# Gated outputs: two buffers for o, the product with the root on two engines, rows turned one place ahead

**Profile.** How to read it: one execution, slowest core, us unless ns; L and a number is a source line. 1 busy time by engine, 2 the same in 40 slices (tenths; PEclk the granted TensorE clock), 3 DMA queues, 4 the chain that set the end, 5 groups by cost and what they waited for, 6 DMA issues and landing times. The chain is left out here.

```text
span 6294.5 us, 115375 instructions
## 1 busy us (share of the span) xinstructions
PE 4993.4 (79%) x33372; PEld 2672.5 (42%) x33372; DVE 4608.0 (73%) x7307; ACT 3510.4 (56%) x6232; POOL 3930.9 (62%) x3099
## 2 busy tenths in 40 slices
PE   5777777757777499986999999999999966667777
PEld 2333333335555233333444444444444434545554
DVE  7999999969898444445777777777777753368987
ACT  4555555523333266655777777777777754423333
POOL 4555555545554222226999999999999965545554
PEclk8889888988888699998999999999999987778888
DMA  0000000000000222222111111111111123300000
GB/s 14 7 7 7 7 6 7 5 16 10 13 10 10 77 73 86 86 87 77 30 29 37 32 31 29 31 40 30 29 30 39 30 55 84 77 18 13 10 13 7
DMA packets 564253, 205.05 MB, mean 33 GB/s; under 512 B 405880, under 2 KB 533050, under 8 KB 563514
## 3 DMA queue, kind: packets, MB, share of 16 engines
q1 hardware_dynamic: 561410, 194.55, 12.5%
q10 hardware_dynamic: 2304, 4.22, 0.2%
HBM read 110.51 MB, written 92.07 MB: 32 GB/s over the span
## 5 line engine op out<-in xcount | busy, mean ns | idle before, releaser
L1499 POOL TENSOR_TENSOR rc_faded<-rc_state,rc_dc 128x768 f32<-128x768 f32 (+1 forms) x2048 | 2128.3, 1060 | 140.6 <-ACT rc_state L1592 27.8
L1532 DVE TENSOR_TENSOR rc_arg<-rc_faded,rc_ps 128x768 f32<-128x768 f32 (+1 forms) x2048 | 1397.2, 682 | 598.8 <-PE rc_ps L1623 598.8
L1592 ACT ACTIVATE rc_state<-rc_arg 128x768 f32<-128x768 f32 (+1 forms) x2048 | 1177.9, 621 | 554.6 <-DVE rc_arg L1532 554.6
L292 POOL TENSOR_TENSOR ss_prod<-ss_state,ss_c_all 128x512 f32<-128x512 f32 x512 | 659.1, 1298 | 539.3 <-ACT ss_c_all L315 287.0
L1623 PE MATMUL rc_ps<-rc_delta,rc_kt 32*128 32x256 f32 x8192 | 735.3, 428 | 183.3 <-DVE rc_delta L1522 110.2
L680 POOL TENSOR_TENSOR f_pv<-f_s,f_v 128x2048 f32<-128x2048 f32 x128 | 576.1, 4501 | 249.6 <-ACT f_s L719 249.3
L1614 PE MATMUL rc_ps<-rc_state,rc_kq 128*32 128x256 f32 x8208 | 654.7, 391 | 0.5 <-ACT rc_state L1592 0.5
L945 PE MATMUL f_ps<-f_qk,f_ident 128*128 128x256 f32 x2048 | 567.2, 439 | 97.4 <-DVE f_qk L825 94.8
L389 DVE TENSOR_TENSOR_SCAN ss_state<-ss_dA,ss_ps 128x512 f32<-128x512 f32 x512 | 618.9, 1211 | 0.5
L483 PE MATMUL ss_ps<-ss_prod,ss_ident 128*128 128x512 f32 x1024 | 553.4, 671 | 0.0
L1632 PE MATMUL rc_ps<-rc_ident 128*128 128x128 f32 x3072 | 547.9, 301 | 0.0
(11 more groups left out here) (249 smaller groups left out, 8163.1 us busy)
## 6 DMA issues: line engine op xcount, KB each, us to landing
sq_d<-rc_delta SPq DMA_DIRECT2D x2048, 8.0 KB
rc_vc<-v_d SPq DMA_DIRECT2D x408, 64.0 KB, 2.3
v_d<-pr_parts SPq DMA_DIRECT2D x384, 64.0 KB
po_s<-sq_d SPq DMA_DIRECT2D x128, 128.0 KB, 3.3
rc_kc<-k_d SPq DMA_DIRECT2D x35, 256.0 KB, 2.6
rc_qc<-q_d SPq DMA_DIRECT2D x35, 256.0 KB, 2.9
rc_dc<-d_d SPq DMA_DIRECT2D x34, 256.0 KB, 3.3
f_xt<-x SPq DMA_DIRECT2D x32, 256.0 KB, 2.9
```

Source lines behind the costliest of these rows:

```text
L292: pool.tensor_tensor(prod[:, k % RP, :], state[:, k % RS, :], c_all[:, n % RC, :], ALU.mult).then_inc(prod_ready, 1)
L1499: pool.tensor_tensor(faded[:, h, c0:c1].rearrange("p (g v) -> p g v", v=RV), state[:, h, c0:c1].rearrange("p (g v) -> p g v", v=RV), bc(dc ...
L1532: nc.vector.tensor_tensor(arg[:, h, c0:c1].rearrange("p (b w) -> p b w", b=n), faded[:, h, c0:c1].rearrange("p (b w) -> p b w", b=n), ps[: ...
L1592: act.activation(state[:, h, COLS[p][0]:COLS[p][1]], arg[:, h, COLS[p][0]:COLS[p][1]], ACT.Tanh).then_inc(state_ready, 1)
```

**Timings so far.**

- time, median of 3: 6304.71 us (6299.03 to 6304.88)
- time of the profiled execution: 6296.61 us
- span of the profiled execution: 6294.5 us
- busy over the span: PE / DVE / ACT / POOL: 79% / 73% / 56% / 62%
- the stage, 5204 to 5500 us (296 us): PE / DVE / ACT / POOL busy: 205.76 / 113.97 / 137.18 / 157.41 us
- granted TensorE clock, over the span / 5204 to 5500 us: 0.905 / 0.72
- the 16 powers on GpSimd (L127), each: 7400 ns
- the 16 products y on GpSimd (L1746), each: 3620 ns

**Task.**

```python
out = Sq * (Sq * jax.nn.sigmoid(Sq))
...
gate = (x @ Wg.T).reshape(b, t, h, hv)
rms = jax.lax.rsqrt(jnp.mean(out * out, axis=-1, keepdims=True) + EPS_RMS)
out = out * rms * o_norm_w * jax.nn.sigmoid(gate)
y = out.reshape(b, t, h * hv) @ Wo.T
...
x = x + y
```

**Patch.**

`o` gets two buffers, taken in turn by batches. The product with the root is cut in two: VectorE multiplies the first two of the four blocks, a batch later than before in its order (behind the next batch's o), GpSimd the last two. TensorE waits for each half by a semaphore of its own, and turns the rows of block tb before it multiplies those of block tb - 1. `y_ready` starts at one, so that VectorE's wait for it is now for the batch before the last one. The change of declarations and of the square's operand (`o[:, mid.slot, ...]`) is left out.

```diff
+        ND = NT // 2
+        def scaled(eng, n, t0, t1):
+            return eng.tensor_tensor(y[:, n.slot, t0:t1, :].rearrange("p n (h v) -> p (n h) v", v=RV),
+                                     o[:, n.slot, t0:t1, :].rearrange("p n (h v) -> p (n h) v", v=RV),
+                                     bc(rms[:, t0:t1, :].rearrange("p n h -> p (n h)").unsqueeze(2), P, (t1 - t0) * RH, RV),
+                                     ALU.mult)
...
             pool.wait_ge(consts_ready, 1)
+            pool.sem_inc(y_ready, 1)
             def body(post, mid, pre):
                 if mid:
+                    if post:
+                        pool.wait_ge(y_ready, post.count() + 1)
                     pool.wait_ge(ss_ready, mid.count())
                     power(pool, rms[:, :, :], ssum[:, :, :], minus_half[:, :, :]).then_inc(rms_ready, 1)
                     pool.wait_ge(rms_ready, mid.count())
                     pool.wait_ge(oe_ready, mid.count())
-                    pool.tensor_tensor(y[:, mid.slot, :, :] ...
-                                       ALU.mult).then_inc(y_ready, 1)
+                    scaled(pool, mid, ND, NT).then_inc(y_ready, 1)
...
                     if post:
                         dve.wait_ge(y_ready, post.count())
-                    nc.vector.tensor_tensor(o[:, :, :], s[:, mid.slot, :, :], e[:, :, :], ALU.mult).then_inc(o_ready, 1)
+                    nc.vector.tensor_tensor(o[:, mid.slot, :, :], s[:, mid.slot, :, :], e[:, :, :], ALU.mult).then_inc(o_ready, 1)
+                if post:
+                    dve.wait_ge(rms_ready, post.count())
+                    dve.wait_ge(oe_ready, post.count())
+                    scaled(nc.vector, post, 0, ND).then_inc(y_first_ready, 1)
+                if mid:
                     dve.wait_ge(o2_ready, mid.count())
...
                 if post:
-                    pe.wait_ge(y_ready, post.count())
-                    for tb in range(NT):
-                        if tb >= 2:
-                            pe.wait_ge(oT_ready, post.count(NT, tb - 1))
-                        for c in range(NVT):
-                            last = nc.tensor.transpose(...)
-                        last.then_inc(oT_ps, 1)
-                        pe.wait_ge(oT_ready, post.count(NT, tb + 1))
-                        for c in range(NVT):
-                            last = nc.tensor.matmul(ps[:, WO + post.slot, tb * P:(tb + 1) * P], oT[:, tb % 2, ...
+                    for tb in range(NT + 1):
+                        if tb < NT:
+                            if tb == 0:
+                                pe.wait_ge(y_first_ready, post.count())
+                            if tb == ND:
+                                pe.wait_ge(y_ready, post.count() + 1)
+                            for c in range(NVT):
+                                last = nc.tensor.transpose(...)
+                            last.then_inc(oT_ps, 1)
+                        if tb > 0:
+                            pe.wait_ge(oT_ready, post.count(NT, tb))
+                            for c in range(NVT):
+                                last = nc.tensor.matmul(ps[:, WO + post.slot, (tb - 1) * P:tb * P], oT[:, (tb - 1) % 2, ...
```

More of the change, by code:

```diff
@@ L1691, in outputs @@
         s, e, o2 = sb("po_s", [P, 2, NT, VD]), sb("po_e", [P, NT, VD]), sb("po_o2", [P, NT, VD])
-        o, eg, y = sb("po_o", [P, NT, VD]), sb("po_eg", [P, NT, VD]), sb("po_y", [P, 2, NT, VD])
+        o, eg, y = sb("po_o", [P, 2, NT, VD]), sb("po_eg", [P, NT, VD]), sb("po_y", [P, 2, NT, VD])
         ssum, rms = sb("po_ssum", [P, NT, RH]), sb("po_rms", [P, NT, RH])
@@ L1700, in outputs @@
         o_ready, o2_ready, oe_ready, ss_ready, rms_ready, y_ready = sem("po_o_ready"), sem("po_o2_ready"), sem("po_oe_ready"), sem("po_ss_ready"), sem("po_rms_ready"), sem("po_y_ready")
+        y_first_ready = sem("po_y_first_ready")
         oT_ps, oT_ready, wo_ps, xn_ready, stored = sem("po_oT_ps"), sem("po_oT_ready"), sem("po_wo_ps"), sem("po_xn_ready"), sem("po_stored")
@@ L1745, in body @@
                     pool.wait_ge(oe_ready, mid.count())
-                    pool.tensor_tensor(y[:, mid.slot, :, :].rearrange("p n (h v) -> p (n h) v", v=RV),
-                                       o[:, :, :].rearrange("p n (h v) -> p (n h) v", v=RV),
-                                       bc(rms[:, :, :].rearrange("p n h -> p (n h)").unsqueeze(2), P, NT * RH, RV),
-                                       ALU.mult).then_inc(y_ready, 1)
+                    scaled(pool, mid, ND, NT).then_inc(y_ready, 1)
             pipelined(pool, body)
@@ L1764, in body @@
                     act.wait_ge(o_ready, mid.count())
-                    act.activation(o2[:, :, :], o[:, :, :], ACT.Square).then_inc(o2_ready, 1)
+                    act.activation(o2[:, :, :], o[:, mid.slot, :, :], ACT.Square).then_inc(o2_ready, 1)
                 if post:
@@ L1794, in body @@
                     dve.wait_ge(eg_ready, mid.count())
-                    nc.vector.tensor_tensor(o[:, :, :], o[:, :, :], eg[:, :, :], ALU.mult).then_inc(oe_ready, 1)
+                    nc.vector.tensor_tensor(o[:, mid.slot, :, :], o[:, mid.slot, :, :], eg[:, :, :], ALU.mult).then_inc(oe_ready, 1)
                     link.end()
@@ L1819, in body @@
                 if post:
-                    pe.wait_ge(y_ready, post.count())
-                    for tb in range(NT):
-                        if tb >= 2:
-                            pe.wait_ge(oT_ready, post.count(NT, tb - 1))
-                        for c in range(NVT):
-                            last = nc.tensor.transpose(ps[:, OT + tb % 2, c * P:(c + 1) * P],
-                                                       y[:, post.slot, tb, c * P:(c + 1) * P], ident[:, :])
-                        last.then_inc(oT_ps, 1)
-                        pe.wait_ge(oT_ready, post.count(NT, tb + 1))
-                        for c in range(NVT):
-                            last = nc.tensor.matmul(ps[:, WO + post.slot, tb * P:(tb + 1) * P], oT[:, tb % 2, c * P:(c + 1) * P],
-                                                    wo[:, c, :], start=(c == 0), stop=(c == NVT - 1))
+                    for tb in range(NT + 1):
[5 more added lines that the diff above has]
+                            for c in range(NVT):
+                                last = nc.tensor.transpose(ps[:, OT + tb % 2, c * P:(c + 1) * P],
+                                                           y[:, post.slot, tb, c * P:(c + 1) * P], ident[:, :])
+                            last.then_inc(oT_ps, 1)
+                        if tb > 0:
+                            pe.wait_ge(oT_ready, post.count(NT, tb))
+                            for c in range(NVT):
+                                last = nc.tensor.matmul(ps[:, WO + post.slot, (tb - 1) * P:tb * P], oT[:, (tb - 1) % 2, c * P:(c + 1) * P],
+                                                        wo[:, c, :], start=(c == 0), stop=(c == NVT - 1))
                     last.then_inc(wo_ps, 1)
```

**Outcome.** Faster: a run takes 1.5% less time than it did.

The changed kernel takes 6207.19 us (median of 4, 6204.97 to 6207.8) against 6304.41 us for the kernel before on the same chip: 97.2 us less, a ratio of 0.9847 with a 95% interval of 0.983 to 0.9864. Its profiled execution has a span of 6203.3 us, 91.2 us under the one of before.

What follows compares the result with a forecast made beforehand. PE with ScalarE was to bound each step: 14.1 us at the high clock, 21.6 us at the low, mixed about 16.1 us. Saving 63 us over 15 steps and some 4 us in the drain gave 6237 us, between 6195 and 6270.

Steps and rivals of the forecast that it cites:

- Two loops set the step before: Gated-output stage, 20.27 us a step: GpSimd's loop (17.99 us) sets it at TensorE's high clock, TensorE's four serial places at low.
- The second o takes VectorE's wait away, and half a product costs it 1.2 us: VectorE in the gated-output stage: its 3.08 us wait for the product goes, half a product adds about 1.2 us.
- The loop through GpSimd's power: GpSimd and VectorE per batch: power, half product and reduction make about 11 us, no longer setting the step.
- The copies hide behind products: TensorE in the gated-output stage: turning rows one place ahead hides ScalarE's copies behind products.
- 14.1 us a step at the high clock: TensorE with ScalarE: gates 3.60 us, about 4.7 us gap, four products of 1.16 us, two transpositions of 0.60 us.
- The gap behind the gates: TensorE, gates to first copy: about 4.7 us, a transposition of 0.60 us and a 4.09 us wait; it stays.
- the four products with two transpositions: TensorE's work behind the gap at the high clock: products of 1.16 us and transpositions of 0.60 us each.
- The mixture of clocks: TensorE runs at the high clock somewhat over half the time, giving a step of about 16.1 us.
- 15 steps of 16.1 us: Gated-output stage: each step falls by 4.2 us from 20.27 us, saving 63 us in 15 steps.
- Some 4 us in the drain: Drain of the gated-output stage: some 4 us saved besides the steps.
- The clock stays low all through, 21.6 us a step: Strongest way to slower: the gap keeps TensorE's clock low, ending near 6325 us; chance of slower 0.05.

**Why the prediction was right, and where its sizes were off.**

The forecast was 6237 us, within 6195 to 6270 us; measured were 6207.19 us. The direction was right, the gain of 97 us was half as large again as the forecast 67 us.

- **The main cause of the gain** is that the step of 20.27 us per batch fell to 14.92 us, which saves 80.3 us over 15 steps, and it took all three parts. With the rows turned ahead alone the step was 18.02 us and the kernel took 6260.6 us; with two buffers for o alone nothing measurable was gained (20.29 us, 6293.5 us against 6300.7 us); turning ahead and two buffers together, the product still whole on GpSimd, gave 16.78 us and 6236.7 us; the half product on VectorE took it to 14.92 us and 6207.2 us. With TensorE's order alone put back the changed kernel took 6256.5 us. The parts do not add: each takes a wait behind which the next one stands.
- **Two loops set the step before**, the one through GpSimd at TensorE's high clock and TensorE's four places in series at the low clock: right, with a loop left out. With the rows turned ahead alone the step was 18.02 us, where the rows before had shown 17.99 us between two powers at the high clock, and VectorE waited for the product in all 15 steps. With the second o alone TensorE's places set it, with 3.61 us a place at the low clock; the steps ran from 17.87 to 22.48 us. Even the shortest, with three of four places at the high level, gained next to nothing over 17.99 us: there o, held up by GpSimd's product (3.48 to 3.73 us for 2.29 us), and TensorE's places behind it are together as long as GpSimd's loop, which the forecast did not see.
- **The second o takes VectorE's wait away, and half a product costs it 1.2 us**: this step failed in part. The semaphore's wait went, but GpSimd's product and VectorE's o and half product do not run beside each other: with the product whole on GpSimd, o took 4031 ns in the mean instead of 2292 ns; in the changed kernel o took 2737 ns and the half product 1962 ns. Moving GpSimd's half to VectorE as well brought them back to 2295 and 1218 ns, the step to 13.53 us and the kernel to 6191.6 us. The long durations were on the path. The loop through GpSimd's power was forecast at about 11 us, too short to set the step. That holds where o starts first (at 5314.52 us; the power had ended 2.1 us before that o did). Where GpSimd's half starts first, it holds up o (3.38 us at 5330.29 us), and the power ahead of it counts after all.
- **The copies hide behind products**: right. In the changed kernel TensorE's products wait 0.7 us for them in the whole stage, against 92.3 us before.
- **14.1 us a step at the high clock: the term that was mis-sized**, by two errors that partly cancel. From the first gates of the loop to the last (5205.46 to 5402.93 us, 13 steps) a step of the changed kernel takes 15.19 us in the mean: 3.60 us of gates, 3.88 us in which TensorE waits for VectorE's half, and 7.71 us from the first transposition to the next gates. From that transposition to the end of the last product it is 7.87 us, against 6.11 us in the last batch, all of it at the high level; so the low level costs 1.76 us a step, and without it the step would be 13.4 us (an estimate from these rows). The gap behind the gates is then 5.2 us (3.88 us, and 1.34 us to the first product) instead of 4.7 us, and what fills it is TensorE's wait for VectorE's half and not ScalarE's copies; the four products with two transpositions take 4.6 us instead of 5.84 us, since they follow each other without a wait (two products in 2.01 us).
- **The mixture of clocks**, 2.0 us a step above 14.1 us to make 16.1 us: nearly right, 1.76 us by the estimate above. The forecast had the high clock in somewhat over half the time; the granted clock was 0.84 from 5220 to 5400 us, which between the levels 1.2 and 2.4 GHz is the high one in two thirds of the time. It fell mostly on the first transpositions and the first one or two products behind the gap. That share was a guess, and that its cost came out so near is luck in part.
- **15 steps of 16.1 us**: 241.5 us, measured 223.8 us. 0.9 us less in each of the steps above make most of that; about 3 us are the last step, 12.85 us from product to product, in which VectorE forms no further o. The forecast saving of 63 us became 80.3 us, 17 of the 30 us by which the time was missed.
- **Some 4 us in the drain**: too little. After the last product the kernel before still ran four places at the low clock; from that product's start to the last sum it took 18.4 us, the changed kernel 7.4 us: 11.0 us. That is 7 us more. The last 6 us lie between executions: the whole times differ by 97.2 us, the profiled spans by 91.2 us.
- **The clock stays low all through, 21.6 us a step**: did not come. The clock was low behind the gap, as in the kernel before, but back within a product or two. Why it came back so soon is not shown: TensorE's old order, put back with its waits of 0.69 us between the places, also had the high level again behind the first product, at a granted clock of 0.87.

**What to carry to other kernels.**

A second buffer removes a semaphore's wait and nothing else: look at what then runs at the same time, and whether those operations can. When an operation takes different times for the same shape, put its start and end beside those of the other engines; if the ends add up, it is a wait that the profile does not call one. And when several loops have nearly the same length, as here (18.0 us through GpSimd, 17.9 to 22.5 us through TensorE's places), a part tried alone can show almost nothing and still be needed.

**What the runs showed of the hardware.**

- Multiplications of two SBUF tiles on VectorE and on GpSimd take turns, a whole instruction at a time, in the order in which they start. A start 0.06 us earlier on GpSimd made o last 5.70 us, a start 0.15 us earlier on VectorE made GpSimd's product last 5.62 us instead of 3.62 us. The profile books this as busy time: 43.8 us for o in the changed kernel, where 36.7 us are work. VectorE's reduction, which reads one tile, started while that product of 5.62 us ran (at 5336.09, 1.04 us before its end) and took its usual 2.29 us. The Trainium skill says the same in "SBUF — State Buffer", section "Who interferes with whom": a VectorE instruction with two SBUF inputs contends with a GpSimd instruction that reads SBUF, and the pair of ports is an exclusive lock. This case's traces agree for the products and the reduction, by the ends above, but not for every instruction of GpSimd that reads SBUF: the power of 128x32 elements, which reads two tiles, was running when an o started at 5332.14 us and went on for 0.99 us, and that o took its usual 2.29 us. There the measurement decides.
- The same TensorE instructions in the same order ran at a granted clock of 0.71 with one idle stretch of 3.89 us ahead of the first product, and at 0.87 with two of 2.65 and 1.02 us. After the same 3.89 us the level was sometimes high again behind the first product (1.97 us, the next 1.17 us) and sometimes not (2.07 us again in the second and third). Which placement of work keeps the high level was not tried by itself and stays open.
